# Decay sums of a gated delta mixer: the scaled triangle built by ScalarE for one f32 product per unit, in place of VectorE's two-part triangle and fp32r products

**Trace summary.** One profiled execution on the slowest core, in us unless ns is written; L12 is line 12 of the kernel. 1 busy time (PEld: TensorE's weight loads), 2 busy tenths in 40 slices (PEclk: granted clock), 3 DMA queues, 4 the chain that ended last, 5 costly groups with the idle time before them and its releaser, 6 DMA issues. The chain is left out here.

```text
span 1268.7 us, 33876 instructions; the slowest of 8 cores (1225.8 to 1268.7 us)
## 1 busy us (share of the span) xinstructions
PE 1115.0 (88%) x14494; PEld 867.5 (68%) x14494; DVE 833.1 (66%) x1933; ACT 550.9 (43%) x1250; POOL 231.1 (18%) x125
## 2 busy tenths in 40 slices
PE   3899998899999996878889998889988899876796
PEld 1344446688888885867767787777867777653785
DVE  6576673545444446477887779887787877844484
ACT  2543404222221231456565646566545655523532
POOL 2221223212021030100040101301021000031441
PEclk9888888888888998679999999999989999978898
DMA  6800004111001000400010002100111002000620
GB/s 221 264 1 1 0 0 136 66 34 67 1 34 67 1 1 1 147 2 3 3 36 3 4 3 103 35 3 3 61 44 36 3 3 102 3 3 1 234 101 17
DMA packets 21542, 58.49 MB, mean 46 GB/s; under 512 B 2320, under 2 KB 7696, under 8 KB 18320
## 3 DMA queue, kind: packets, MB, share of 16 engines
q1 hardware_dynamic: 21392, 56.33, 13.0%
HBM read 55.80 MB, written 0.52 MB: 44 GB/s over the span
## 5 line engine op out<-in xcount | busy, mean ns | idle before, releaser
L2291 PE MATMUL banks<-x_hi,ups 128*128 128x256 f32 x768 | 178.3, 308 | 6.8 <-PEq L29 4.1
L1884 DVE SCALAR_TENSOR_TENSOR b_conv<-b_raw,b_taps,b_conv 128x256 f32<-128x256 f32 x312 | 144.7, 506 | 37.6 <-ACT b_conv L1567 34.8
L2291 PEld LDWEIGHTS banks<-x_hi,ups 128*128 128x128 f32 x768 | 133.5, 199 | 12.6 <-issue 5.2
L968 DVE TENSOR_TENSOR f_h<-banks,f_silu 128x512 f32<-128x512 f32 (+1 forms) x48 | 28.7, 601 | 159.3 <-PE banks L1046 133.7
L1046 PE MATMUL banks<-x_hi,ups 128*128 128x512 f32 (+1 forms) x384 | 114.5, 385 | 16.2 <-ACT f_silu L891 7.3
L2291 PE MATMUL banks<-x_lo,ups 128*128 128x256 f32 x384 | 111.8, 291 | 0.9 <-issue 0.9
L1046 PEld LDWEIGHTS banks<-x_hi,ups 128*128 128x128 f32 x384 | 76.2, 210 | 29.0 <-ACT f_silu L891 8.1
L1046 PE MATMUL banks<-x_hi,f_w_hi 128*128 128x512 f32 (+1 forms) x192 | 73.5, 383 | 9.0 <-ACT f_silu L891 5.9
L2291 PEld LDWEIGHTS banks<-x_lo,ups 128*128 128x128 f32 x384 | 76.7, 200 | 3.1 <-issue 2.0
L558 PE MATMUL banks<-a_xc,a_w_in 128*128 128x512 f32 x144 | 76.1, 699 | 0.0
L1638 ACT COPY b_small_X<-banks 128x128 f32<-128x128 f32 x160 | 38.6, 266 | 82.3 <-PE banks L2382 54.7
(11 more groups left out here) (346 smaller groups left out, 2645.6 us busy)
## 6 DMA issues: line engine op xcount, KB each, us to landing
stage<-in_b_qkvz SPq DMA_DIRECT2D x8, 1024.0 KB, 10.0
stage<-in_ffn_gate SPq DMA_DIRECT2D x6, 1024.0 KB, 6.2
stage<-in_ffn_up SPq DMA_DIRECT2D x6, 1024.0 KB, 7.1
stage<-in_ffn_down SPq DMA_DIRECT2D x6, 1024.0 KB, 5.6
b_w_z<-in_b_qkvz SPq DMA_DIRECT2D x8, 512.0 KB, 4.6
b_o_cur<-in_b_out SPq DMA_DIRECT2D x4, 1024.0 KB, 5.9
a_w_in<-in_a_in SPq DMA_DIRECT2D x4, 768.0 KB, 14.1
a_gate<-in_x SPq DMA_DIRECT2D x2, 1024.0 KB, 8.6
```

Source lines behind the costliest of these rows:

```text
L968: dve.tensor_tensor(h[:, r, :], up_ps[:, r % 2, 0:TT], silu[:, r % 2, :], ALU.mult).then_inc(s_h, 1)
L1884: dve.scalar_tensor_tensor(conv[:, i, b, :], raw[:, i, b, tap:tap + 2 * P], taps[:, HEADS * (q // PAIRS) + b, i, tap:tap + 1], conv[:, i, ...
L2291: mm = pe.matmul(flat(bank[i % 2])[:, 2 * P * b:2 * P * (b + 1)], wt[:, k, b, i * P:(i + 1) * P], xt[:, k, at:at + 2 * P], start=(k == 0 a ...
```

**Timings so far.**

| | before |
|---|---|
| median of 2 runs | 1270.63 us (1269.52 to 1271.75) |
| the profiled execution's own time | 1270.5 us |
| its span, slowest core | 1268.7 us |
| busy over the span: TensorE, VectorE, ScalarE, GpSimd | 1115.0, 833.1, 550.9, 231.1 us |
| in 679 to 749 us, of 70 us: TensorE, VectorE, ScalarE | 63.91, 56.30, 44.53 us |
| in 819 to 889 us, of 70 us: TensorE, VectorE, ScalarE | 63.94, 56.55, 42.31 us |
| granted TensorE clock in 541 to 1141 us | 0.97 |
| in 600 to 1100 us: L2329, the second product, 27 of them | 395 ns each |
| in 600 to 1100 us: VectorE's convolutions L1884 wait for ScalarE's first taps L1567 | 27.1 us, 15 times |
| in 600 to 1100 us: TensorE L2404 waits for ScalarE's small copies L1638 | 7.3 us, 27 times |

**Reference program.**

```python
g = -jnp.exp(A_log) * jax.nn.softplus(a + dt_bias)        # log decay, one number per token and head

def step(S, xs):
    qt, kt, vt, gt, bt = xs
    S = S * jnp.exp(gt)[..., None, None]
    kv = jnp.einsum('bhk,bhkv->bhv', kt, S)
    delta = (vt - kv) * bt[..., None]
    S = S + jnp.einsum('bhk,bhkv->bhkv', kt, delta)
    o = jnp.einsum('bhk,bhkv->bhv', qt * scale, S)
    return (S, o)
```

**Patch.** ScalarE now scales the lower triangle by g of one unit, a 128x128 copy with a scale per partition, 4 per flight; TensorE uses it as weights of one plain f32 product per unit against the unscaled upper triangle. VectorE's `log_decays` and the preparation of high and low parts are gone. The ScalarE copies of step c are put behind levels 0, 1, 2 or the copies around it, and 3; on entry all eight of step 0 stand ahead of the first value copies.

```diff
             def decays(f, m):
-                pe.wait_ge(s["gU"], 2 * (2 * m + f + 1))
+                pe.wait_ge(s["span"], U * (2 * m + f + 1))
...
-                pe.matmul(front[f][:, :, :], after_r[:, :], g_hi[:, :, :], start=True, stop=False)
-                pe.matmul(front[f][:, :, :], after_r[:, :], g_lo[:, :, :], start=False, stop=True).then_inc(s["dt"], 1)
+                for u in range(U):
+                    mm = pe.matmul(front[f][:, u, :], spans[f][:, u, :], upto[:, :], start=True, stop=True)
+                mm.then_inc(s["dt"], 1)
...
+            def scaled_spans(f, m, units=range(U)):
+                act.wait_ge(s["dt"], max(2 * m + f - 1, 0))
+                for u in units:
+                    act.activation(spans[f][:, u, :], after[:, :], ACT.Copy, scale=of_unit(0, f, m, u)
+                                   ).then_inc(s["span"], 1)
...
                 if inverts:
                     level(n, 0)
                 if comes:
+                    scaled_spans(0, c, range(0, U // 2))
                     if turn_begins:
                         copy_raw(K, c)
                     else:
                         copy_raw(V, c)
                 if inverts:
                     level(n, 1)
+                if comes:
+                    scaled_spans(0, c, range(U // 2, U))
...
                 if comes:
+                    scaled_spans(1, c, range(0, U // 2))
                     if turn_begins:
                         first_tap(V, c)
                     else:
...
                 if inverts:
                     level(n, 3)
+                if comes:
+                    scaled_spans(1, c, range(U // 2, U))
...
             act.activation(tab[:, 1, :, :], ba[:, :, 0:VH], ACT.Sigmoid).then_inc(s["soft"], 1)
+            act.wait_ge(s["tab"], 3)
+            for f in FLIGHTS:
+                scaled_spans(f, 0)
             for i in (V, V + 1):
                 copy_raw(i, 0)
                 first_tap(i, 0)
...
-            chain(dve.tensor_copy(after_r[:, :], after[:, :]))
-            chain(dve.tensor_copy(tab_hi[:, :, :], tab[:, 0, :, :]))
-            chain(dve.tensor_tensor(tab_lo[:, :, :], tab[:, 0, :, :], tab_hi[:, :, :], ALU.subtract))
...
-            def log_decays(f, m):
-
-                dve.wait_ge(s["dt"], 2 * m + f)
-                mm = 2 * (m % PAIRS) + f
-                for out, part in ((g_hi, tab_hi), (g_lo, tab_lo)):
-                    dve.tensor_tensor(out[:, :, :], upto[:, :].rearrange("p (u t) -> p u t", u=1).to_broadcast([P, U, P]),
-                                      part[:, mm, U * (m // PAIRS):U * (m // PAIRS + 1)].rearrange("p (u t) -> p u t", t=1)
-                                      .to_broadcast([P, U, P]), ALU.mult).then_inc(s["gU"], 1)
...
                 if inverts:
                     off_diagonal(n)
-                if comes:
-                    log_decays(0, c)
                 convolutions(5)
...
                 if comes:
-                    log_decays(1, c)
                     scales(c)
...
             dve.wait_ge(s["xlo"], KD)
-            log_decays(0, 0)
             key_scales(0)
...
             halo(V, 1)
-            log_decays(1, 0)
```

More of the change, by code:

```diff
@@ L1126, in __init__ @@
     def __init__(self, nc, ctx, tokens, KD):
-        used, again = [], [[("g_hi", 512, F32R), ("tab_hi", 128, F32R), ("tab_lo", 128, F32)],
-                           [("g_lo", 512, F32R), ("after_r", 128, F32R)], [("junk", 512, F32)], [("d_end", 512, F32)]]
+        used, again = [], [[("span0", 512, F32)], [("span1", 512, F32)], [("junk", 512, F32)], [("d_end", 512, F32)]]
         self.ups = ctx.enter_context(nc.sbuf_tensor("ups", [P, 2, 2, 2048], F32R))
@@ L1137, in __init__ @@
                 early.enter_context(nc.sbuf_tensor(f"kept{k}", [P, rest], F32))
-        self.g_hi, self.tab_hi, self.tab_lo, self.g_lo, self.after_r, self.junk, self.d_end = used
+        *self.spans, self.junk, self.d_end = used
         self.downs = ctx.enter_context(nc.sbuf_tensor("downs", [P, 2, 2048], F32R))
@@ L1302, in delta_mixer @@
         shared = lead_in.shared
[L1303 to L1306, removed]
+        *spans, junk, d_end = (a[:, :].rearrange("p (u t) -> p u t", t=P)
+                               for a in (*shared.spans, shared.junk, shared.d_end))
         d = sb("d", [P, UU, P])
@@ L1407, in delta_mixer @@
             "joins", "mask", "warm", "xhi", "xlo", "store",
-            "halo_k", "halo_v", "silu_k", "silu_q", "silu_v", "zact", "gU", "dt", "em", "emm", "ktok", "qtok", "ktoks", "ss", "ssq",
+            "halo_k", "halo_v", "silu_k", "silu_q", "silu_v", "zact", "span", "dt", "em", "emm", "ktok", "qtok", "ktoks", "ss", "ssq",
             "sse", "rr", "scal", "nr", "qscal", "vtok", "vtoks", "at", "qk", "atm", "pt",
```

**Forecast.** The prediction took TensorE, busy about nine tenths of the delta mixer, to bound the kernel there. Its terms summed as 1270.6 - 5 - 3 + 1.5 + 2 = 1266 us, with a range of 1256 to 1275 us.

**Outcome.** Change in run time: +1.6%.

The changed kernel takes 1282.28 us in the median (20 runs) against 1271.75 us of the kernel before on the same chips (19 runs). The ratio is 1.0161 with a 95% interval of 1.0108 to 1.0215: it is slower; the interval leaves open whether by more than 2%. The medians are over all runs, while the ratio leaves out runs in which one die was at a lower clock than the other, so it is not their quotient. The measured time lies outside the predicted range of 1256 to 1275 us, and the direction was wrong.

A forecast was written before the change was run, and what follows sets the result against it.

The forecast's parts named there:

- the products: Delta mixer, TensorE: four 128x128 f32 products at 0.6 us replace a pair at 0.7 us, saving 0.1 us 32 times, 3 us.
- VectorE's freed time: Delta mixer, step boundary: of 56 us of removed VectorE multiplications, only 0.3 us per step over 16 steps gained, 5 us.
- ScalarE's copies in the steps: Delta mixer steps: two more copies before a first tap, 0.6 us a step, mostly filled by TensorE's projections; 2 us lost.
- the entry: Entry to the delta mixer: eight scaled copies precede the first value copies, VectorE gets 2.8 us back; 1.5 us lost.
- its strongest way to the other side: Delta mixer: copies delay taps and inversion's small copies 0.6 us in 16 steps, boundary gives nothing; 1278 us, no chance stated.
- flight 0: Its VectorE multiplication pair runs late in the step; removing it only lengthens VectorE's 1.47 us wait for TensorE.
- flight 1: Its VectorE multiplication pair ends at the step boundary; removing it gains 0.2 to 0.4 us a step, taken as 0.3 us.

**Why the prediction was wrong.**

The prediction was a gain of 4 to 5 us, 1266 us; measured were 1282.28 us against 1271.75 us, a ratio of 1.0161 (1.0108 to 1.0215).

**The cause.** Two costs of similar size, both in the delta mixer, where TensorE is busy for about nine tenths of the time: TensorE's four plain f32 products take longer than the two fp32r products that they replace, and ScalarE's scaled copies hold up the inversion. Over 14 steps of the mixer, each piece of a step averaged over the cores that had the full granted clock in it, the kernel took 517.1 us before and 527.7 us after. With ScalarE's scaled copies made for the first step only (the later decay sums are then not those of the reference), the changed kernel took 522.2 us: of the 10.6 us, 5.5 us are the copies. The other 5.1 us stay when the copies are gone, and are put down to the four f32 products; the two stretches of a step that contain the decay products are 4.7 us longer than before, with the copies and without. Built into the kernel before, the f32 products with one of VectorE's two multiplications left cost 7.8 us, and the copies alone cost 4.8 us; the two do not add up exactly. All 15 steps from the first to the last key product, at the clock as granted, became 10.7 us longer in the median of the cores.

Of the prediction's four terms, the products (-3 us), VectorE's freed time (-5), ScalarE's copies in the steps (+2) and the entry (+1.5) measured about +5, 0, +5 and +1.6 us. That adds up to some 12 us slower; the medians differ by 10.5 us.

**The products, the step that failed.** The prediction took 0.1 us per flight off TensorE, 3 us in all. It read a group of eight 128x128 f32 records with 1.05 us as eight products, and halved it for four. A plain f32 product is two records in the trace: the changed kernel shows 240 records for 120 products. Four such products take 1.06 us, the fp32r pair of 512 columns took 0.72 us. The term was 0.34 us per flight the other way, 11 us of TensorE's busy time (496.80 to 507.85 us on one core), of which 4.7 us lengthened the two stretches that hold it. The program text behind the row would have told it: the key products, the products of the keys with themselves ahead of each inversion, are a loop over four.

With four fp32r products in their place, and the low part of the log decay left out, a flight took 0.64 us, one record each, and the 14 steps 520.1 us. The Trainium skill, "FP8 and Floating Point Precision", section "TensorE Precision Notes", says that true FP32 takes four passes through the array. This trace shows two records for a 128x128 product, and 1.06 against 0.64 us for four of them, weight loads included: a factor of 1.7 over fp32r at this size. How many passes a record stands for the trace does not show; for this kernel the measured times decide.

**ScalarE's copies, the other term that was mis-sized.** The prediction charged 2 us in the steps for copies ahead of first taps, and held that projections on TensorE would fill the rest. Added to the kernel before, with nothing reading them, they cost 4.8 us, all of it between the levels of the inversion. The 0.6 us by which a first tap was to be late were right: in the changed kernel it starts 0.6 us later with the copies than without. That projections would fill the gap was wrong: of the 0.6 us a step, 0.34 to 0.39 us came through (4.8 and 5.5 us over 14 steps). The path is seen in two waits. On one core VectorE's convolutions waited 40.7 us for first taps with the copies and 33.7 us without (40.0 and 34.4 us in the mean of the cores). TensorE waited 3.2 and 1.2 us for the half that VectorE copies ahead of level 5. VectorE runs in program order, so a late tap puts back the convolution, and with it the work on the matrices that the next level needs. That ScalarE was busy for less than two thirds of the stage did not help, because its copies stand in fixed places of its order. The prediction named late taps and late small copies, for which TensorE waits directly, as its strongest way to the other side, at 1278 us. Half of that is the path measured: the late taps cost time, by way of VectorE. The small copies did not: from the first to the second products of the levels, where TensorE needs them, the 14 steps took 70.6 us before, 70.4 us with the copies alone added and 70.2 us in the changed kernel. That 1278 us lies close to the measured time is luck in part, since the dearer products are not in it.

**VectorE's freed time.** That the multiplications lay off the path for flight 0 was right. For flight 1 the prediction still counted 0.3 us a step, 5 us. Measured was nothing: with both multiplications put back into the changed kernel the 14 steps took 527.6 us for 527.7 us. At the step boundary VectorE came earlier to the decay-weighted matrices, but in the changed kernel idled 0.89 us ahead of them, until about the end of the key products. The idle time ahead of the copies that end the inversion was 61.6 us in the changed kernel and 34.4 us with the work put back. Where ScalarE had no copies the relief may be worth something: the f32 products took 524.9 us with one multiplication per flight left on VectorE and 522.2 us with none, but that pair also differs in who scales which triangle.

**The entry** was priced right: 1.5 us were predicted, and from the sums of the log decay to the first key product it grew from 7.1 to 8.7 us.

**What stays open.** The stage explains 10.7 us of the median, and the medians of the whole kernels differ by 10.5 us. The ratio of 1.0161 would be 20 us; what of that lies beyond the stage could not be told from the spread of the granted clock. With four fp32r products per flight and the copies made for the first step only, the stretches with the decay products were 3.4 us shorter than before and the levels of the inversion 3.6 us longer; what holds the sum at 517 us was not isolated. Nor was it why the f32 products alone, in the kernel before, also lengthened the levels, by 2.8 us.

**What to carry to other kernels.**

Before the cost of one operation is taken from a row, divide its count by the operations in the program: a plain f32 product may stand as two records, and then four products of 128 columns cost more than two fp32r ones of 512 (1.06 against 0.72 us here). Moving 41 us of work from an engine that is busy eight tenths of a stage to one that is busy six tenths gains nothing if the first one only waits longer for TensorE; ask of the receiving engine not how busy it is, but what stands behind the new work in its order. And compare variants by a stretch of the trace at full granted clock when the whole time spreads by more than the effect.

**What the runs showed of the hardware.**

- An f32 product of 128x128 is two MATMUL records; four products take 1.06 us at full clock, four fp32r products of the same size 0.64 us, and two fp32r products of 512 columns 0.72 us.
- The scaled copy of a 128x128 tile from SBUF to SBUF takes 400 ns on ScalarE, the one from PSUM before took 371 ns; in groups of two or more it adds about 0.35 us each (41.8 us busy for 120).
- The granted clock differs between cores, in the stage alone from 0.87 to 0.99 in one run, and then two cores took 597 and 600 us for the 15 steps where the others took 564 to 569 us.
